# Cross attention: the ones matmuls run over a GpSimd sum of the two key chunks

## The chip, the cores and the metric

The kernel runs on one core of one Trainium2 chip, as a single program. The metric is the time of one execution on the device in microseconds (us). Engines are named as in the profile: PE is TensorE, DVE is VectorE, ACT is ScalarE, POOL is GpSimd, SP is SyncE, and PEld are the weight loads of PE.

## The reference, cut to what matters

Four layers run one after the other over x (128 batches of 32 tokens, 128 features, f32). Each layer has a cross attention to a context of 257 keys per batch, a self attention and a feed forward block. The change is in the cross attentions of layers 1, 2 and 3. That of layer 1 reads:

```python
q = jax.nn.relu(queries @ Wq + bq)
k = jax.nn.relu(keys @ Wk + bk)
v = jax.nn.relu(values @ Wv + bv)
q, k, v = (_split_heads(q), _split_heads(k), _split_heads(v))
scores = jnp.einsum('bhqd,bhkd->bhqk', q, k) / jnp.sqrt(jnp.float32(dk))
attn = jax.nn.softmax(scores, axis=-1)
y = jnp.einsum('bhqk,bhkd->bhqd', attn, v)
return jax.nn.relu(y @ Wo + bo)
```

There are 16 heads of 8 features. Layers 2 and 3 do the same without the relu; layer 2 has no query projection and layer 3 no output projection.

## The kernel before

Three of the twelve stages come from one function, `cross_attention` (L411): the stages of layers 1, 2 and 3, called the first, second and third stage below. Each works through 32 tiles of 128 tokens, that is four batches (b = 0 to 3) of 32 queries. The engines run in program order and meet at semaphores only; the order is written by hand. Each engine has a function `one(r)` for a round r, and a round has eight steps s = 0 to 7. The middle rounds are a loop of two rounds; the first and last ones are written out.

A round works on several tiles at once. In step s PE multiplies the scores of the round's own tile for half a batch (L555) into PSUM banks 0 and 1, which are the only buffer for scores; DVE takes their maximum over the 257 keys (L787) and copies the last key's score (L788), and the scores of the next step wait for that (`max_ready`). For a tile further back, PE computes the scores anew with the keys on the partitions (L560), subtracts the maximum by a matmul (L565), and ACT writes the exponential to `pT` (L706, `exp_ready`). This runs three steps behind: the half batches u = 0 to 4 of the tile before come in steps 3 to 7, and u = 5 to 7 in steps 0 to 2 of the round after. Two buffers of `pT` alternate by batch.

In odd steps (`on_columns`, L611) PE takes one batch of `pT`. The 256 keys other than the last lie in two chunks (c) of 128 on the partitions. For each chunk it multiplies four head groups (g) by the values into bank PV (L620), and four by a matrix of ones into bank SUM (L624), which gives the sum of the probabilities. The profile shows each f32 matmul as two instructions, so a chunk has eight of either. The last key comes by two small matmuls (L606, L608). After batch 3, in step 3, PV and SUM are full: ACT and DVE read them in step 4 (L700, L784). POOL then picks each head's own lanes: a multiplication by a mask (L528), two additions of halves (L534), one more (L538, `lanes_ready`). In step 6 DVE takes the reciprocal of the sum (L828) and multiplies (L830), and ACT adds the bias (L740) for the output matmul (L640 or L642) in step 0 of the next round.

What else is in the way: at step 0 DVE splits the maxima of the tile before into three bf16 parts (L755 to L762), then adds the finished output to x (L770 and L773 or L775, in the third stage L768). At step 2 it normalises the next tile's tokens (L806), for which POOL computes the factor (L513, L515). In the first stage DVE also clears the values from PSUM (L823) in each even step, work that ACT does in the other two (L733). POOL further spreads the queries over head lanes (L505, twice a round: for steps 0 and 4), copies the last keys (L544) and places the last key's values (L521). SP loads the context two tiles ahead.

Of the kernel before, what the change touches and what calls it, by code (L numbers as in the profile page):

```python
# [19 lines left out]
ALU = mybir.AluOpType  # L20
# [3 lines left out]
P = 128  # L24
# [386 lines left out]
def cross_attention(k, q_w, q_b, k_w, k_b, v_w, v_b, o_w, o_b, relu, a):  # L411
# [29 lines left out]
    turned_written, exp_ready = PerTile(k.sig("probs_T_written"), 8), PerTile(k.sig("exp_ready"), 8)  # L441
    last_scores, last_probs = PerTile(k.sig("last_scores"), 1), PerTile(k.sig("last_probs"), 1)
# [16 lines left out]
    ctx, kT, vS, pT, qT, qbd = (a[n] for n in ("ctx", "kT", "vS", "pT", "qT", "qbd"))  # L459
# [5 lines left out]
    vS = vS.rearrange("p n (b c d) -> p n b c d", b=NB, c=2)  # L465
    pT = pT.rearrange("p n (t c q) -> p n t c q", t=4, c=2)
    keys_of = ctx.rearrange("p n (b m) -> p n b m", b=NB)
# [35 lines left out]
    def pool(pool):  # L503
# [4 lines left out]

        def one(r):
            if r.coming:  # L510
                t = r.t + 1
                pool.wait_ge(var.sem, var.at(t, 1))
                pool.tensor_tensor(k.vareps[:, :], k.meanvar[:, 1:2], k.ln_eps[:, :], ALU.add).then_inc(pool_step.sem, 1)  # L513
                pool.wait_ge(pool_step.sem, pool_step.at(t, 1))
                pool.tensor_tensor(k.rstd[:, :], k.vareps[:, :], k.minus_half[:, 0:1], ALU.pow).then_inc(rstd.sem, 1)  # L515
            if r.own:
                pool.wait_ge(q_ready.sem, q_ready.at(r.t, 1))
                pool.wait_ge(turned_written.sem, turned_written.at(r.t + -2, 8))
                spread(r.t, 2)
                pool.wait_ge(read.sem, read.at(r.t, "vlast"))  # L520
                pool.tensor_tensor(vl_own[:, r.t.odd, :].rearrange("p (b t d) -> p b t d", b=NB, t=4),  # L521
                                   bc(vl[:, :].rearrange("p (t d) -> p t d", t=4), 1, NB),
                                   bc(k.c("ident")[:, 64:80].rearrange("p (b t) -> p b t", b=NB), 3, 32), ALU.mult
                                   ).then_inc(vl_ready.sem, 1)
            if r.ended:
                t = r.t + -2
                pool.wait_ge(pv_read.sem, pv_read.at(t, 1))
                pool.tensor_tensor(heads[:, 0, :], heads[:, 0, :], lane_mask, ALU.mult).then_inc(lane_step.sem, 1)  # L528
                pool.wait_ge(sum_read.sem, sum_read.at(t, 1))
# [3 lines left out]
                for n in range(2):  # L533
# [5 lines left out]
                                   ).then_inc(lanes_ready.sem, 1)  # L539
            if r.coming:  # L540
                t = r.t + 1
                pool.wait_ge(loaded[t.odd].sem, loaded[t.odd].at(t))
                pool.wait_ge(read.sem, read.at(r.t, "q" if has_q else "x"))
                pool.tensor_tensor(last_keys[:, :].rearrange("p (b t) -> p b t", b=NB), bc(keys_of[:, t.odd, :, KEYS - 1], 2, 4),  # L544
                                   bc(k.zero4[:, :], 1, NB), ALU.add).then_inc(last_key_kept.sem, 1)
                pool.wait_ge(turned_written.sem, turned_written.at(r.t + -1, 4))
                spread(t, 0)

# [3 lines left out]
    def pe(pe):  # L552
# [58 lines left out]
        def on_columns(r, s):  # L611
            there, t, b = weighted(r, s)
            if there:
# [3 lines left out]
                for c in range(2):  # L617
# [4 lines left out]
                    for g in range(4):  # L622
                        q = slice(32 * g, 32 * g + 32)
                        mm = pe.matmul(SUM[q, cols], k.c("ones")[:, 0:32], pT[:, b % 2, g, c, :], start=False, stop=(c == 1),  # L624
                                       skip_group_check=True)
# [221 lines left out]
def cross_buffers(k):  # L847
    return k.scratch({"ctx": [P, 2, NB * KEYS], "kT": [P, 2, NB * KEYS], "vS": [P, 2, NB * 256], "pT": [P, 2, 1024],
                      "qT": [P, P], "qbd": [P, 2, 512], "negm": [P, 2, P], "last": [P, 2, 16], "last_sum": [P, 16],
# [3012 lines left out]
```

## Time and profile before

| | |
|---|---|
| median of three timed runs | 5199.73 us (5198.51 to 5201.67) |
| span of the profiled execution | 5215.6 us |
| PE busy | 4631.6 us, 89% |
| DVE busy | 3166.8 us, 61% |
| ACT busy | 2151.2 us, 41% |
| POOL busy | 1853.0 us, 36% |
| L624 (ones), 6144 instructions | 308.7 us busy |
| L620 (values), 6144 instructions | 317.9 us busy |
| L706 (exponential), 768 instructions | 458.5 us busy, 597 ns each |

The span lies 15.9 us above the median; that is the distance between the one execution that was profiled and the timed ones. The busy shares are averages over twelve stages of different kinds, so the rows further down come from steady rounds of the three cross attention stages. They run from about 1530 to 2130, 2740 to 3290 and 3760 to 4315 us of the span. The scratch buffers are laid out once for the three stages.

### The profile page before, as it was taken

The page shows a single profiled execution, that of the slowest core. Times are in us where ns is not written, and L with a number is a line of the kernel's source. Part 1 is how long each engine was busy: PE and PEld are TensorE (multiplying, and loading weights), DVE is VectorE, ACT ScalarE, POOL GpSimd, SP SyncE. Part 2 cuts the span into 40 slices and gives each one's busy share as a digit, 9 for nine tenths or more (in the row PEclk, how much of TensorE's full clock was granted, in tenths as well). Part 3 has the DMA queues.
Part 4 walks back from the last instruction along what each step waited for, and adds up shares of the span by engine and source line. Part 5 has one row for each costly group of instructions (what it writes and reads, how often), then busy time and mean ns, then how long its engine had stood idle before and what let it go on. Part 6 is the DMA issues. An engine that isn't in the chain of part 4 may idle for free.

```text
span 5215.6 us, 141331 instructions
## 1 busy us (share of the span) xinstructions
PE 4631.6 (89%) x50169; PEld 3668.8 (70%) x50169; DVE 3166.8 (61%) x9513; ACT 2151.2 (41%) x5339; POOL 1853.0 (36%) x2796
## 2 busy tenths in 40 slices
PE   4999999989989999895929999777899998988999
PEld 3777777779957777674627777665577777875776
DVE  3777777756646666554425666685566657874443
ACT  1444444422224444341214555342255554553333
POOL 2555555521013333344143344791034434430000
PEclk8999999999989999996968999898899998988999
DMA  6000000000001010000220111001211100005666
GB/s 204 18 17 18 18 18 18 18 3 1 2 13 34 28 32 28 1 0 25 66 64 30 32 32 33 1 0 49 61 32 34 32 25 1 0 0 122 143 144 133
DMA packets 112438, 199.72 MB, mean 38 GB/s; under 512 B 13315, under 2 KB 54659, under 8 KB 111259
## 3 DMA queue, kind: packets, MB, share of 16 engines
q1 hardware_dynamic: 108147, 188.67, 13.9%
q0 software_dynamic: 4096, 8.40, 0.6%
q8 instruction: 129, 2.11, 0.2%
q14 instruction: 66, 0.54, 0.0%
HBM read 183.29 MB, written 18.97 MB: 39 GB/s over the span
## 4 chain that ended last, share of the span: by engine, by line
PE 74%; DVE 9%; issue 6%; ACT 4%; POOL 3%; SPq 1%; DMA 1%; another core or an unknown queue 1%; POOLq 1%; DVEq 0%; ACTq 0%
PE psum_banks L555 6%; PE psum_banks L3089 6%; PE psum_banks L3098 5%; PE psum_banks L560 5%; PE psum_banks L620 4%; PE psum_banks L664 4%; PE psum_banks L671 3%; PE psum_banks L1637 3%; PE psum_banks L624 3%; PE psum_banks L1672 2%; PE psum_banks L2117 2%; PE psum_banks L2784 2%; PE psum_banks L1613 2%; ACT scratch L1755 1%; PE psum_banks L2104 1%
## 5 line engine op out<-in xcount | busy, mean ns | idle before, releaser
L787 DVE TENSOR_REDUCE scratch<-psum_banks 128x2 f32<-128x514 f32 x768 | 531.4, 692 | 410.0 <-PE psum_banks L555 406.0
L706 ACT ACTIVATE scratch<-psum_banks 128x512 f32<-128x512 f32 x768 | 458.5, 597 | 490.3 <-PE psum_banks L565 485.0
L560 PE MATMUL psum_banks<-scratch 32*128 32x128 f32 x6144 | 638.5, 309 | 8.2 <-ACT scratch L706 6.1
L555 PE MATMUL psum_banks<-scratch 32*128 32x257 f32 x3072 | 575.4, 440 | 50.3 <-DVE scratch L788 50.2
L560 PEld LDWEIGHTS psum_banks<-scratch 32*128 32x128 f32 x6144 | 475.7, 185 | 17.3 <-ACT scratch L706 8.6
L555 PEld LDWEIGHTS psum_banks<-scratch 32*128 32x128 f32 x3072 | 254.7, 188 | 272.1 <-issue 175.4
L3098 PEld LDWEIGHTS psum_banks<-w_L_ffn_down,scratch 128*128 128x128 f32 (+1 forms) x2560 | 335.3, 193 | 156.3 <-issue 127.3
L3089 PE MATMUL psum_banks<-scratch,w_L_ffn_up 128*128 128x512 f32 (+1 forms) x752 | 381.1, 602 | 8.4 <-DVE scratch L3276 8.4
L3276 DVE TENSOR_TENSOR scratch<-scratch 128x512 f32<-128x512 f32 x304 | 210.3, 692 | 268.4 <-ACT scratch L3142 233.9
L3142 ACT ACTIVATE scratch<-psum_banks 128x512 f32<-128x512 f32 x320 | 190.7, 597 | 430.1 <-PE psum_banks L3089 430.0
L565 PE MATMUL psum_banks<-shift_T,own_batch 32*128 32x128 bf16 x3072 | 350.9, 214 | 0.0
L3098 PE MATMUL psum_banks<-w_L_ffn_down,scratch 128*128 128x128 f32 (+1 forms) x2560 | 342.3, 277 | 9.6 <-DVE scratch L3276 9.6
L620 PE MATMUL psum_banks<-scratch 128*32 128x128 f32 x6144 | 317.9, 279 | 1.5 <-ACT scratch L706 1.5
L624 PE MATMUL psum_banks<-scratch,consts 128*32 128x128 f32 x6144 | 308.7, 273 | 0.0
L1755 ACT ACTIVATE scratch<-psum_banks,scratch 128x258 f32<-128x258 f32 x512 | 238.0, 471 | 98.6 <-DVE scratch L1840 97.8
L513 POOL TENSOR_TENSOR ln_vareps<-ln_meanvar,ln_eps 128x1 f32<-128x1 f32 x96 | 18.2, 189 | 719.3 <-DVE ln_meanvar L797 719.3
L728 ACT ACTIVATE scratch<-psum_banks,c_L_xattn_bk 128x256 f32<-128x256 f32 x384 | 182.1, 474 | 221.4 <-PE psum_banks L671 221.0
L1534 POOL TENSOR_TENSOR scratch<-scratch 128x512 f32<-128x512 f32 x256 | 268.8, 1050 | 0.0
L1613 PE MATMUL psum_banks<-scratch 128*128 128x257 f32 x1024 | 267.0, 383 | 1.3 <-ACT scratch L1772 0.8
L1637 PE MATMUL psum_banks<-scratch 128*128 128x512 f32 x512 | 247.7, 605 | 11.4 <-ACT scratch L1765 10.7
L1613 PEld LDWEIGHTS psum_banks<-scratch 128*128 128x128 f32 x1024 | 179.7, 190 | 55.6 <-issue 39.9
L521 POOL TENSOR_TENSOR scratch<-scratch,consts 128x512 f32<-128x512 f32 x96 | 100.6, 1048 | 305.9 <-DVE scratch L814 208.3
(496 smaller groups left out, 12244.0 us busy)
## 6 DMA issues: line engine op xcount, KB each, us to landing
scratch<-route_T SPq DMA_DIRECT2D x136, 512.0 KB, 7.5
scratch<-in_ctx SPq DMA_DIRECT2D x99, 514.0 KB
scratch<-in_ctx_rows SPq DMA_DIRECT2D x130, 128.0 KB, 2.1
scratch<-route_T SPq DMA_DIRECT2D x8, 1024.0 KB, 9.1
expert_rows<-in_ctx SPq DMA_DIRECT2D x10, 512.0 KB, 17.4
scratch<-expert_rows SPq DMA_DIRECT2D x16, 192.0 KB, 2.7
expert_out<-scratch SPq DMA_DIRECT2D x16, 192.0 KB, 2.1
w_L_ffn_up<-in_L_ffn_up SPq DMA_DIRECT2D x1, 2992.0 KB
```

The source lines that it names most:

```text
L555: return pe.matmul(S[:, g % 2, :], qbd[q, t.odd, (s // 2) * P:(s // 2 + 1) * P], kT_of[q, t.odd, s // 2, :], start=True, stop=True)
L560: return pe.matmul(W[:, g % 2, c * P:(c + 1) * P], kT_of[q, t.odd, b, c * P:(c + 1) * P], qbd[q, t.odd, b * P:(b + 1) * P], start=True, st ...
L565: return pe.matmul(W[:, g % 2, c * P:(c + 1) * P], own_batch[q, b:b + 1].to_broadcast([32, P]), shiftT[q, t.odd, :], start=False, stop=Tru ...
L620: pe.matmul(PV[q, cols], vS[:, t.odd, b, c, q], pT[:, b % 2, g, c, :], start=False, stop=(c == 1), skip_group_check=True)
L624: mm = pe.matmul(SUM[q, cols], k.c("ones")[:, 0:32], pT[:, b % 2, g, c, :], start=False, stop=(c == 1), skip_group_check=True)
L706: act.activation(pT[:, b % 2, 2 * h:2 * h + 2].rearrange("p t c q -> p t (c q)"), W, ACT.Exp).then_inc(exp_ready.sem, 1)
L787: dve.tensor_reduce(parts[:, r.t.odd, 2 * h:2 * h + 2, 0, b], S, X_AXIS, ALU.max, negate=True)
L1613: mm = pe.matmul(S[:, t, 0:KEYS], qa[:, t, b * P:(b + 1) * P], a["zT"][:, b % 2, :], start=True, stop=True, skip_group_check=True)
L1637: mm = pe.matmul(PV[:, :], zk_of[:, b, c, :], a["pT"][:, c, :], start=(c == 0), stop=(c == 1))
L1755: ins = act.activation(a["p"][:, 4 * (b % 2) + t, :], S[:, t, 0:W], ACT.Exp, bias=a["negm"][:, u:u + 1], accum_out=a["rs"][:, u:u + 1])
L3089: mm = pe.matmul(U(u, o)[0:rows(c), :], up_cols(c, o), x, start=True, stop=True)
L3098: mm = pe.matmul(Y[g % 2][:, i * P:(i + 1) * P], a["h"][0:rows(c), u % 3, i * P:(i + 1) * P], down[0:rows(c), c, :], start=(c == 0 and i = ...
```

## The change

A new buffer `pF` (two of 512 columns) and a new semaphore. For each half batch u POOL adds the two key chunks of `pT` into `pF` once the exponential is written (`fold`, one instruction of 128x256 f32 for two head groups; eight for a tile). The ones matmuls of a batch run once over `pF`, behind all matmuls over the values, and wait for the batch's second fold. POOL's other work keeps its order; the eight folds are put between it, one per step.

```diff
+        def fold(r, s):
+            there, t, u = behind(r, s)
+            if there:
+                b, h = divmod(u, 2)
+                two = slice(2 * h, 2 * h + 2)
+                pool.wait_ge(exp_ready.sem, exp_ready.at(t, u + 1))
+                pool.tensor_tensor(pF[:, b % 2, two, :], pT[:, b % 2, two, 0, :], pT[:, b % 2, two, 1, :], ALU.add
+                                   ).then_inc(folded.sem, 1)
+
         def one(r):
+            fold(r, 0)
+            fold(r, 1)
             if r.coming:
                 t = r.t + 1
                 pool.wait_ge(var.sem, var.at(t, 1))
...
                 spread(r.t, 2)
+            fold(r, 2)
+            fold(r, 3)
+            if r.own:
                 pool.wait_ge(read.sem, read.at(r.t, "vlast"))
...
+            fold(r, 4)
             if r.ended:
                 t = r.t + -2
                 pool.wait_ge(pv_read.sem, pv_read.at(t, 1))
                 pool.tensor_tensor(heads[:, 0, :], heads[:, 0, :], lane_mask, ALU.mult).then_inc(lane_step.sem, 1)
+            fold(r, 5)
+            if r.ended:
+                t = r.t + -2
                 pool.wait_ge(sum_read.sem, sum_read.at(t, 1))
...
                 pool.tensor_tensor(lanes.rearrange("p n (b q) -> p n b q", b=NB), halves[:, :, :, 0], halves[:, :, :, 1], ALU.add
                                    ).then_inc(lanes_ready.sem, 1)
+            fold(r, 6)
             if r.coming:
...
                 spread(t, 0)
+            fold(r, 7)
...
-                    for g in range(4):
-                        q = slice(32 * g, 32 * g + 32)
-                        mm = pe.matmul(SUM[q, cols], k.c("ones")[:, 0:32], pT[:, b % 2, g, c, :], start=False, stop=(c == 1),
-                                       skip_group_check=True)
+                pe.wait_ge(folded.sem, folded.at(t, 2 * b + 2))
+                for g in range(4):
+                    q = slice(32 * g, 32 * g + 32)
+                    mm = pe.matmul(SUM[q, cols], k.c("ones")[:, 0:32], pF[:, b % 2, g, :], start=False, stop=True,
+                                   skip_group_check=True)
                 mm.then_inc(pv_done.sem, 1)
```

## Rows read from the trace of the kernel before

**Rows 1.** Busy us by stretch: PE, PEld, DVE, ACT, POOL, then PEclk, DMA, GB/s.
```profile
1800.00:1817.76 17.76, 16.60 (x307) 13.20 (x307) 11.78 (x38) 8.49 (x19) 6.51 (x10) 1.00 0.09 30
...
2900.00:2916.00 16.00, 16.00 (x312) 12.72 (x308) 10.36 (x33) 9.22 (x22) 6.48 (x10) 1.00 0.11 33
...
4000.00:4016.00 16.00, 16.00 (x310) 12.88 (x306) 10.17 (x31) 9.47 (x22) 6.54 (x10) 1.00 0.10 33
```

**Rows 2.** Timeline, first stage: start us, us, engine line [idle before <-releaser].
```profile
1801.63 0.60 ACT L706 ACTIVATE scratch<-psum_banks 128x512 f32<-128x512 f32 x1 [1.31 <-PE psum_banks L565]
...
1802.34 0.18 DVE L760 TENSOR_TENSOR scratch<-scratch,shift_high 128x16 f32<-128x16 f32 x1
...
1804.67 0.18 PEld L555 LDWEIGHTS psum_banks<-scratch 32*128 32x128 f32 x1 [0.25 <-DVE scratch L788]
...
1811.15 0.48 PE L555 MATMUL psum_banks<-scratch 32*128 32x257 f32 x1
...
1817.28 0.29 DVE L830 TENSOR_TENSOR scratch<-scratch 128x128 f32<-128x128 f32 x1
...
1818.30 0.48 PE L555 MATMUL psum_banks<-scratch 32*128 32x257 f32 x1 [1.16 <-DVE scratch L788]
```

**Rows 3.** Timeline, second stage, from step 5 to the next round.
```profile
2903.96 0.48 PE L555 MATMUL psum_banks<-scratch 32*128 32x257 f32 x1
...
2904.70 1.41 POOL L534 TENSOR_TENSOR scratch<-scratch 128x256 f32<-128x256 f32 x2
...
2904.89 0.60 ACT L706 ACTIVATE scratch<-psum_banks 128x512 f32<-128x512 f32 x1
...
2906.27 0.72 POOL L538 TENSOR_TENSOR scratch<-scratch 128x256 f32<-128x256 f32 x1 [0.16 <-POOL scratch L534]
...
2907.28 0.94 DVE L828 RECIPROCAL scratch<-scratch 128x128 f32<-128x128 f32 x1
...
2908.34 0.29 DVE L830 TENSOR_TENSOR scratch<-scratch 128x128 f32<-128x128 f32 x1
...
2909.61 0.48 PE L555 MATMUL psum_banks<-scratch 32*128 32x257 f32 x1
```

**Rows 4.** Timeline, second stage, two neighbouring groups in step 5.
```profile
2905.07 0.40 PE L624 MATMUL psum_banks<-scratch,consts 128*32 128x128 f32 x8
...
2905.29 0.40 PE L620 MATMUL psum_banks<-scratch 128*32 128x128 f32 x8
```

**Rows 5.** Timeline, three stretches in which POOL and DVE run at once.
```profile
3315.28 1.04 POOL L936 TENSOR_TENSOR scratch<-scratch,consts 128x512 f32<-128x512 f32 x1 [1.15 <-PE psum_banks L1085]
3315.46 0.94 DVE L1267 TENSOR_TENSOR scratch<-scratch,consts 128x64 f32<-128x64 f32 x1
...
3323.54 0.23 DVE L1267 TENSOR_TENSOR scratch<-scratch,consts 128x64 f32<-128x64 f32 x1
...
3816.40 0.21 POOL L544 TENSOR_TENSOR scratch<-scratch,zero 128x16 f32<-128x16 f32 x1 [0.87 <-ACT scratch L723]
3816.57 0.61 POOL L505 TENSOR_TENSOR scratch<-scratch,consts 128x256 f32<-128x256 f32 x1
3816.89 0.44 DVE L830 TENSOR_TENSOR scratch<-scratch 128x128 f32<-128x128 f32 x1
```

**Rows 6.** Timeline, third stage: scores of step 5 and of the next round.
```profile
4006.38 0.48 PE L555 MATMUL psum_banks<-scratch 32*128 32x257 f32 x1
...
4012.25 0.48 PE L555 MATMUL psum_banks<-scratch 32*128 32x257 f32 x1
```

**Rows 7.** Timeline, second stage, steps 0 to 2 of the round.
```profile
2910.53 0.60 ACT L706 ACTIVATE scratch<-psum_banks 128x512 f32<-128x512 f32 x1 [0.91 <-PE psum_banks L565]
...
2911.35 0.17 DVE L760 TENSOR_TENSOR scratch<-scratch,shift_high 128x16 f32<-128x16 f32 x1
...
2913.13 0.15 DVE L788 COPY scratch<-psum_banks 128x2 f32<-128x2 f32 x1
...
2913.60 0.48 PE L555 MATMUL psum_banks<-scratch 32*128 32x257 f32 x1
```

More of the change, by code:

```diff
@@ L441, in cross_attention @@
     turned_written, exp_ready = PerTile(k.sig("probs_T_written"), 8), PerTile(k.sig("exp_ready"), 8)
+    folded = PerTile(k.sig("key_halves_folded"), 8)
     last_scores, last_probs = PerTile(k.sig("last_scores"), 1), PerTile(k.sig("last_probs"), 1)
@@ L458, in cross_attention @@
     bo = k.rows(o_b, P) if has_o else None
-    ctx, kT, vS, pT, qT, qbd = (a[n] for n in ("ctx", "kT", "vS", "pT", "qT", "qbd"))
+    ctx, kT, vS, pT, pF, qT, qbd = (a[n] for n in ("ctx", "kT", "vS", "pT", "pF", "qT", "qbd"))
     negm, last, last_sum, last_p, last_pT, last_keys, vl, vl_own, sum_own, rest = (
@@ L466, in cross_attention @@
     pT = pT.rearrange("p n (t c q) -> p n t c q", t=4, c=2)
+    pF = pF.rearrange("p n (t q) -> p n t q", t=4)
     keys_of = ctx.rearrange("p n (b m) -> p n b m", b=NB)
@@ L848, in cross_buffers @@
     return k.scratch({"ctx": [P, 2, NB * KEYS], "kT": [P, 2, NB * KEYS], "vS": [P, 2, NB * 256], "pT": [P, 2, 1024],
-                      "qT": [P, P], "qbd": [P, 2, 512], "negm": [P, 2, P], "last": [P, 2, 16], "last_sum": [P, 16],
+                      "pF": [P, 2, 512], "qT": [P, P], "qbd": [P, 2, 512], "negm": [P, 2, P], "last": [P, 2, 16], "last_sum": [P, 16],
                       "last_p": [P, P], "last_pT": [P, 2, P], "last_keys": [P, 16], "vl": [P, P], "vl_own": [P, 2, 512],
```

## Prediction, made before the changed kernel ran

> **What bounds the kernel now.** The change touches the three cross attention stages alone, so I read one steady round (one tile of 128 tokens, eight steps) of each. First the busy table by stretch [rows 1]: in the second and third stage PE is busy all of 16.00 us, in the first 16.60 of 17.76 us, at a granted clock of 1.00; POOL is busy about 6.5 us in each. So the second and third stage are bound by PE, and in the first PE waits for something. Then the timeline. In the first stage the first scores matmul (L555) of a round sat idle for 1.16 us and that of step 2 for 0.25 us, both until DVE's L788 [rows 2]: there DVE ends last in two steps of eight. The scores have one buffer (banks 0 and 1), so L555 of every step waits for the maximum (L787, L788) of the step before, and whatever is ahead of that maximum in DVE's program comes between. In the second stage that path has little room: the reciprocal L828 starts 0.29 us after POOL's L538, which it needs (2906.27 + 0.72 = 2906.99 to 2907.28), then L830, L787 and L788 follow, and the next round's L555 comes at 2909.61 [rows 3].
>
> **What is removed.** Of 32 ones matmuls of a tile (L624) 16 go, one group of eight instructions in each odd step. The two groups of a step start 0.22 us from their neighbours (2905.07 to 2905.29) [rows 4], so an odd step of PE is 0.22 us shorter where PE ends last: 0.88 us per tile at most. What is kept of it is decided step by step below. The weight loads of the removed group go with it; they lie beside the matmuls.
>
> **What is added on POOL.** Eight additions of 128x256 f32 per tile. POOL's instructions of this shape took 0.61 us (L505, both operands broadcast) [rows 5] and 0.72 us (L538, two full operands from two regions) [rows 3]; the fold has two full operands, so I take 0.72 us and keep 0.61 us as the lower end. The upper end is the 1.04 us of a 128x512 form [rows 5]; I give it little, as half that width is what the fold has. POOL's work becomes 6.5 + 5.8 = 12.3 us of a 16 us round, so POOL doesn't bound by its sum, but it works in program order, and the folds stand in front of work that others wait for: fold 1 ahead of L513 and L515 (DVE's L806 waits), folds 4 and 5 ahead of L534 and L538 (DVE's L828 waits, and behind it the maximum of step 7 and so PE), fold 6 ahead of L544 and L505 (the query spread, for which step 0 waits). Fold 1 ends just as the variance comes, and the spread then ends before the later start of the next round: I cost both at nothing, and at 0.72 us a round each if that cover is gone. No DMA is moved.
>
> **The wait that PE gets.** Ahead of the ones matmuls PE waits for the second fold of its batch; behind that wait stand the next step's scores. The exponential that feeds this fold was issued a whole step earlier, about 2 us, against 0.72 us of fold: hidden, except for fold 6, which comes behind L538. It ends 5.3 us after the start of step 5 by the chain below, when PE has a stall in any case. A wait that is met already I take at 0; its bound is the 0.12 us between L828's end and L830, two instructions tied by a signal [rows 3].
>
> **The chain through L538, second stage.** From the start of step 5 (L555, 2903.96): the exponential L706 ends at 2904.89 + 0.60, which is +1.53; a signal 0.08 (between 0 and the 0.12 above); fold 5 0.72, so +2.33. Fold 4 is no term: L534 starts at 2904.70 now, right behind L528; 0.72 us later is 2905.42, and fold 5 can't start before 2905.57. Then L534 twice and L538: 1.57 from start to start and 0.72, so +4.62. A signal, 0.08, and L828 starts at +4.70; L830 1.06 later, at +5.76 [rows 3]; the next L555 follows L830 by 1.02 (1817.28 to 1818.30, where PE does wait for DVE) [rows 2]: +6.78. Now it is 2909.61 - 2903.96 = 5.65. So this stretch grows by 1.13 us, and the shorter steps 5 and 7 give nothing. In the third stage it is 4012.25 - 4006.38 = 5.87 now [rows 6], so it grows by 0.91 us. In the first stage L830 starts at 1817.28 - 1811.15 = 6.13 already [rows 2], later than 5.76: no loss, but no gain in step 7 either.
>
> **Two instructions at one time.** DVE's L830, two operands from SBUF, takes 0.29 us alone [rows 3]; once it started 0.32 us behind the start of POOL's L505 and took 0.44 us [rows 5]. L1267 takes 0.23 us where no POOL operation of that kind runs, and 0.94 us where it started 0.18 us behind POOL's L936 of 1.04 us. Both ends fit one reading: DVE's instruction goes ahead when about 0.15 us of POOL's is left (3816.57 + 0.61 - 0.15 = 3817.03, plus 0.29 is 3817.32, seen 3817.33; 3315.28 + 1.04 - 0.15 + 0.23 = 3316.40, seen 3316.40). In the cross attention stages POOL is idle now while DVE splits the maxima at step 0 (L755, L760, L762). Fold 0 takes that place.
> By the Trainium skill (SBUF — State Buffer, Who interferes with whom) a VectorE instruction with two SBUF inputs contends with a GpSimd instruction that reads SBUF, and the later one is shut out for the whole instruction. Taken to the fold's very end, that would make each loss below 0.15 us larger, some 15 to 25 us in all; the rows above show the release earlier, so the sum goes by them.
> Second stage: the exponential of step 0 ends at 2911.13, fold 0 runs from 2911.21 to 2911.93; L760 wants 2911.35 and gets 2911.78: 0.43 us late. L788 of step 1 then ends at 2913.28 + 0.43 = 2913.71 and L555 of step 2 comes 0.05 behind it, at 2913.76 for 2913.60 now [rows 7]. So this stretch loses 0.16 us where 0.22 would be gained. I take the same for the third stage. First stage: fold 0 from 1802.31 to 1803.03, L760 wants 1802.34 and gets 1802.88: 0.54 us, all of it on the path, as L555 of step 2 waits for DVE there [rows 2].
> The same for L830. In the second and third stage fold 6 ends at +5.34, L544 starts, L505 0.17 behind it [rows 5], from 5.51 to 6.12, and L830 at 5.76 gets 5.97: 0.2 us; as POOL's neighbours start a little early I take 0.12. In the first stage fold 7 starts at about 6.0 to 6.1 and L830 at 6.13: between 0 and 0.55, taken as 0.40, since the fold comes first by these sums.
>
> **The sum.** Step 3 is bound by PE in all stages and keeps its 0.22 us. Per round: second stage +0.16 - 0.22 + 1.13 + 0.12 = +1.19; third +0.16 - 0.22 + 0.91 + 0.12 = +0.97; first +0.54 - 0.22 + 0.40 = +0.72. Rounds that have a tile of their own and two behind it are 30, and 29 of them are followed by another: 29 x (1.19 + 0.97 + 0.72) = 83.5 us. The last rounds of a stage have no scores, and there a fold stands between an exponential and the last ones matmuls: 1 us a stage, from the 0.72 us and two signals. In all +87 us. The profiled execution's span would be 5215.6 + 87 = 5302.6 us; it was 15.9 us above the median of the timed runs (5199.73), and I keep that distance: **5287 us**, 1.7% slower.
>
> **Rivals.**
> The forecast: chance 0.60.
> *DVE isn't held up* (the folds fall beside L760 and L830, or their operands don't meet): the chain alone. Second stage -0.22 - 0.22 + 1.13 = +0.69, third +0.47, first -0.22; 29 x 0.94 = 27, with the last rounds 30: 5230 us. For it: the fold starts only 0.03 to 0.14 us ahead of L760. Against: [rows 5]. Chance 0.20.
> *Faster: PE keeps everything*, because L538 doesn't come late: 30 x 0.88 x 2 in the second and third stage and 30 x 0.22 in the first, 59 us: 5141 us. It decides at L828: true if folds 4 and 5 together push L538 by less than the 0.29 us of room. For it: PE's busy time is the bound in two stages of three [rows 1]. Against: fold 5 alone takes twice the room. Chance 0.06.
> *Losses and gains cancel*, where the fold takes 0.61 us, DVE isn't held up and the met wait is free: within 10 us of now. Chance 0.06.
> *The folds are dearer* (nearer 1.04 us, or PE's and POOL's reads of the same buffer meet): above 5308 us; at 1.04 us the chain and the hold-up grow by some 0.3 us each, 29 x 3 x 0.6 = 52 us more. Chance 0.08.
>
> **Range and chances.** With 0.61 us in place of 0.72 the forecast falls by some 17 us, with no hold-up as well to about 5220; a longer signal or a fold 0.1 us dearer brings it to some 5308. So 5220 to 5308. A run of this kernel can tell 0.2%, about 10 us, from no change. Faster by more 0.06, within it 0.07, slower 0.87.
>
> **What the profile would show.** L624 halves to 3072 instructions; the fold's line shows 768 POOL instructions with a mean near 0.72 us; L828 gets an idle time released by L538 in the second and third stage; L760's time grows from 0.17 to some 0.6 us; L555 at the start of a round waits about 1 us for L788 in all three stages; PE's busy share falls below 95% in the second and third stage. If L760 keeps 0.17 us the second mechanism is wrong, and if L555 shows no wait for L788 in the second stage the chain is.

## The result and the profile after

The changed kernel took 5326.68 us (median of 4 runs, 5317.06 to 5333.48), 1.0242 times the time of before, with an interval of 1.023 to 1.0254. The forecast was 5287 us with a range up to 5308: slower it is, but by 127 us instead of 87. The profiled execution's span is 5331.7 us. The span of before (5215.6 us) had a routing stage without any change in it at 351.5 us that took some 334 us in this and the later profiles; that is about the distance between that span and its median, and so the medians differ by more than the spans.

The three cross attention stages took 606.1, 560.2 and 560.1 us from their first to their last instruction and now take 648.7, 619.3 and 589.6: +42.6, +59.1 and +29.5, in all 131. By the forecast's working they would have grown by some 22, 35.5 and 29. So the third stage's total came as forecast, and 44 us more than forecast lie in the first and second (40 by the medians: 127 for 87). All line numbers are those of the kernel that ran: the scores are now L577 (L555 before), the fold L517, the halves L554 (L534), the last lane addition L558 (L538), the reciprocal L851 (L828), the output multiplication L853 (L830), the maximum L810 and the copy behind it L811 (L787, L788), the split's subtraction L783 (L760).

From the page of the changed kernel, the busy line and two of the costliest groups:

```profile
PE 4645.4 (87%) x47097; PEld 3636.6 (68%) x47097; DVE 3251.6 (61%) x9513; ACT 2160.2 (41%) x5339; POOL 2390.5 (45%) x3564
...
L517 POOL TENSOR_TENSOR scratch<-scratch 128x256 f32<-128x256 f32 x768 | 559.1, 728 | 555.0 <-ACT scratch L729 554.3
...
L577 PE MATMUL psum_banks<-scratch 32*128 32x257 f32 x3072 | 596.9, 450 | 161.1 <-DVE scratch L811 157.8
```

PE has 3072 instructions less and yet more busy time than before (4631.6 us), and its mean granted clock fell from 0.941 to 0.928. The scores wait 158 us for DVE's copy of the last key's score.

The busy table by stretch of the changed kernel (columns as in [rows 1]; the eighth is the granted clock): two stretches of the first stage, two of the second, one of the third, then a long step 0 of the second stage, and last the ends of the three stages, after their last scores:

```profile
1833.00:1851.00 18.00, 17.12 (x275) 13.14 (x275) 11.77 (x35) 8.10 (x17) 11.85 (x18) 0.91 0.09 29
1851.00:1869.00 18.00, 15.85 (x275) 12.32 (x275) 12.50 (x37) 8.50 (x18) 11.59 (x19) 1.00 0.09 29
2894.00:2911.00 17.00, 15.70 (x273) 12.02 (x273) 10.82 (x34) 9.02 (x21) 11.63 (x19) 1.00 0.10 31
2911.00:2929.00 18.00, 17.09 (x273) 12.98 (x273) 10.88 (x34) 9.39 (x21) 11.68 (x18) 0.91 0.09 29
4088.33:4105.33 17.00, 15.70 (x275) 12.08 (x275) 11.05 (x32) 9.59 (x22) 12.10 (x18) 1.00 0.10 31
...
2930.16:2934.00 3.84, 3.84 (x28) 2.96 (x28) 2.29 (x9) 0.71 (x2) 0.72 (x1) 0.56 0.00 0
2934.00:2936.00 2.00, 2.00 (x55) 1.68 (x56) 1.31 (x6) 1.35 (x3) 0.34 (x1) 1.00 0.00 0
...
2131.00:2169.90 38.90, 28.89 (x352) 20.43 (x342) 9.73 (x23) 9.57 (x18) 16.97 (x23) 0.55 0.01 1
3334.00:3367.00 33.00, 29.68 (x350) 21.22 (x350) 7.37 (x19) 8.93 (x18) 13.95 (x19) 0.54 0.00 1
4391.60:4424.00 32.40, 22.64 (x349) 15.98 (x349) 8.59 (x19) 9.69 (x18) 17.11 (x23) 0.71 0.00 1
```

Against [rows 1]: PE is no longer busy through the second and third stage, and the clock, 1.00 in all three rows of before, is 0.91 in some stretches. Rounds differ now: in the first stage about every other one is some 0.5 us longer than its neighbour, in the second nine of some 28 are longer by about 1 us, in the steady third stage none. The long ones have their extra time in steps 0 and 1, where the clock falls towards the lower of its two levels, 1.2 GHz (a clock of 0.50), and comes back to 1.00 within the round. The last rounds of the first two stages run near 0.50 for most of their length. Those of the second stage before (a stretch of the same kind of work; same columns) had the full clock until the last matmuls:

```profile
3261.00:3282.00 21.00, 17.88 (x396) 13.96 (x392) 5.82 (x18) 8.46 (x16) 3.39 (x4) 1.00 0.01 2
```

The 350 instructions of the changed kernel take 11.8 us more of PE's time than the 396 of this row.

The timeline of the second stage of the changed kernel, from step 5 to step 0 of the next round, in a stretch at full clock (answers to [rows 3] and [rows 7]):

```profile
2887.44 0.48 PE L577 MATMUL psum_banks<-scratch 32*128 32x257 f32 x1
...
2888.36 0.60 ACT L729 ACTIVATE scratch<-psum_banks 128x512 f32<-128x512 f32 x1
...
2889.04 0.72 POOL L517 TENSOR_TENSOR scratch<-scratch 128x256 f32<-128x256 f32 x1 [0.23 <-ACT scratch L729]
2889.72 1.41 POOL L554 TENSOR_TENSOR scratch<-scratch 128x256 f32<-128x256 f32 x2
2891.21 0.73 POOL L558 TENSOR_TENSOR scratch<-scratch 128x256 f32<-128x256 f32 x1
...
2891.97 0.95 DVE L851 RECIPROCAL scratch<-scratch 128x128 f32<-128x128 f32 x1 [1.35 <-POOL scratch L558]
2893.05 0.47 DVE L853 TENSOR_TENSOR scratch<-scratch 128x128 f32<-128x128 f32 x1
...
2894.24 0.48 PE L577 MATMUL psum_banks<-scratch 32*128 32x257 f32 x1 [1.14 <-DVE scratch L811]
...
2896.01 0.72 POOL L517 TENSOR_TENSOR scratch<-scratch 128x256 f32<-128x256 f32 x1 [1.92 <-ACT scratch L729]
...
2896.04 0.72 DVE L783 TENSOR_TENSOR scratch<-scratch,shift_high 128x16 f32<-128x16 f32 x1
```

From scores to scores it is 2894.24 - 2887.44 = 6.80 us, for a forecast of 6.78 and 0.12 of hold-up. The reciprocal waits 1.35 us for L558, the multiplication takes 0.47 us instead of 0.29, and the split's subtraction 0.72 instead of 0.17.

### The profile page after: what moved, and what is told of

The parts are those of the page before. It is cut to its first block, busy times and chain, and to the rows that moved or that the text cites. A ratio compares the mean times of both kernels' runs of the same rounds, so it can differ in the third digit from the quotient of the medians.

```text
span 5331.7 us, 136796 instructions
## 1 busy us (share of the span) xinstructions
PE 4645.4 (87%) x47097; PEld 3636.6 (68%) x47097; DVE 3251.6 (61%) x9513; ACT 2160.2 (41%) x5339; POOL 2390.5 (45%) x3564
## 4 chain that ended last, share of the span: by engine, by line
PE 54%; issue 15%; POOL 14%; DVE 10%; ACT 4%; SPq 1%; POOLq 1%; DMA 1%; DVEq 1%; ACTq 0%
PE psum_banks L3112 6%; PE psum_banks L3121 5%; POOL scratch L517 5%; PE psum_banks L1660 3%; PE psum_banks L577 3%; PE psum_banks L1695 2%; PE psum_banks L2140 2%; PE psum_banks L582 2%; PE psum_banks L2807 2%; POOL scratch L554 2%; PE psum_banks L1636 2%; POOL scratch L545 2%; PE psum_banks L694 1%; PE psum_banks L687 1%; ACT scratch L1778 1%
## 5 line engine op out<-in xcount | busy, mean ns | idle before, releaser
L517 POOL TENSOR_TENSOR scratch<-scratch 128x256 f32<-128x256 f32 x768 | 559.1, 728 | 555.0 <-ACT scratch L729 554.3
L810 DVE TENSOR_REDUCE scratch<-psum_banks 128x2 f32<-128x514 f32 x768 | 530.8, 691 | 378.1 <-PE psum_banks L577 376.6
L577 PE MATMUL psum_banks<-scratch 32*128 32x257 f32 x3072 | 596.9, 450 | 161.1 <-DVE scratch L811 157.8
L582 PE MATMUL psum_banks<-scratch 32*128 32x128 f32 x6144 | 670.8, 321 | 6.9 <-ACT scratch L729 4.7
L577 PEld LDWEIGHTS psum_banks<-scratch 32*128 32x128 f32 x3072 | 267.4, 193 | 400.0 <-DVE scratch L811 247.1
L582 PEld LDWEIGHTS psum_banks<-scratch 32*128 32x128 f32 x6144 | 500.9, 194 | 21.7 <-ACT scratch L729 8.8
L587 PE MATMUL psum_banks<-shift_T,own_batch 32*128 32x128 bf16 x3072 | 362.3, 221 | 0.0
L642 PE MATMUL psum_banks<-scratch 128*32 128x128 f32 x6144 | 261.0, 290 | 0.7 <-ACT scratch L729 0.7
L959 POOL TENSOR_TENSOR scratch<-scratch,consts 128x512 f32<-128x512 f32 x128 | 142.8, 1126 | 168.2 <-PE psum_banks L1103 130.8
L1863 DVE TENSOR_REDUCE scratch<-psum_banks 128x2 f32<-128x516 f32 x256 | 176.7, 690 | 39.2 <-PE psum_banks L1636 34.6
```

The source lines that it names most:

```text
L517: pool.tensor_tensor(pF[:, b % 2, two, :], pT[:, b % 2, two, 0, :], pT[:, b % 2, two, 1, :], ALU.add).then_inc(folded.sem, 1)
L577: return pe.matmul(S[:, g % 2, :], qbd[q, t.odd, (s // 2) * P:(s // 2 + 1) * P], kT_of[q, t.odd, s // 2, :], start=True, stop=True)
L582: return pe.matmul(W[:, g % 2, c * P:(c + 1) * P], kT_of[q, t.odd, b, c * P:(c + 1) * P], qbd[q, t.odd, b * P:(b + 1) * P], start=True, st ...
L587: return pe.matmul(W[:, g % 2, c * P:(c + 1) * P], own_batch[q, b:b + 1].to_broadcast([32, P]), shiftT[q, t.odd, :], start=False, stop=Tru ...
L810: dve.tensor_reduce(parts[:, r.t.odd, 2 * h:2 * h + 2, 0, b], S, X_AXIS, ALU.max, negate=True)
```

## The experiments

The kernel before took 5197 to 5199 us beside them. "Rounds" are means over a stage's steady rounds (the fifth to the twenty-ninth), first, second, third stage, from the first scores of a round to those of the next; before they are 17.71, 16.07 and 16.15 us, in the changed kernel 18.78, 17.75 and 17.08. "The last rounds" is the stretch from a stage's last scores to its end: 29.5, 29.5 and 29.0 us before, 39.3, 40.2 and 32.8 after. Times of single steps are medians, so that a few rounds at a fallen clock don't move them.

**Each half of the change alone.** e1 has PE's half, without folds; the sums are left out.

```diff
-                    for g in range(4):   # for each chunk
-                        mm = pe.matmul(SUM[q, cols], k.c("ones")[:, 0:32], pT[:, b % 2, g, c, :], start=False, stop=(c == 1), ...)
+                for g in range(4):
+                    mm = pe.matmul(SUM[q, cols], k.c("ones")[:, 0:32], k.c("ones"), start=False, stop=True, ...)
```

> PE's part of the change alone on the kernel before: 16 ones matmuls a tile in place of 32, no fold, no new wait. They run over a constant, so the sum of the probabilities is left out and the output is not the attention's. If the removed matmuls lie on the path where PE ends last (the prediction's 0.22 us a step): 0.88 us a round in the second and third stage, 0.22 us in the first, 31 x 1.76 + 30 x 0.22 = 61 us less than before, 5139 us (5130 to 5150), and steps 1, 5 and 7 of the second stage at 1.65 us where 1.87 us were seen. If they were hidden beside something else: 5200 us within 10.

Measured: 5145.64 us, ratio 0.9896 (0.9879 to 0.9913); rounds 17.61, 15.24 and 15.29. e2 has POOL's half: the folds of the changed kernel, with the 32 ones matmuls of before and no wait of PE for a fold (ACT waits for them before it writes the buffer again).

```diff
-                pe.wait_ge(folded.sem, folded.at(t, 2 * b + 2))
...
-                    mm = pe.matmul(SUM[q, cols], k.c("ones")[:, 0:32], pF[:, b % 2, g, :], start=False, stop=True, ...)
+                        mm = pe.matmul(SUM[q, cols], k.c("ones")[:, 0:32], pT[:, b % 2, g, c, :], start=False, stop=(c == 1), ...)
...
+                    act.wait_ge(folded.sem, folded.at(t, 2 * b - 2))
```

> POOL's part alone: the eight folds run as in the changed kernel, the ones matmuls stay 32 a tile over the probabilities, and PE waits for no fold (ACT waits for the folds before it overwrites their source, which is met long before). If the loss comes by what the folds hold up (L538 late, then DVE's reciprocal; DVE's two operand instructions late): as the changed kernel (5327 us) plus 90 x 0.22 us for step 3, less up to 20 us if a shorter idle time of PE keeps its clock up: 5325 to 5347 us. If it is PE's wait for the folds that costs: about 5200 to 5215 us.

Measured: 5324.59 us, ratio 1.0246 (1.0227 to 1.0266); rounds 19.24, 17.64 and 17.31. So the folds cost 127 us by standing on POOL, and with them there the shorter work of PE brings nothing on balance (5326.68 with it): it takes 0.58 us off the three stages' rounds together, some 17 us, and the last rounds, at 39.3, 40.2 and 32.8 us, are 20 us longer than in e2. e1 and e2 also show what each half does to the last rounds. From the busy tables of e1 (second and third stage), then of e2 (all three):

```profile
3221.30:3250.00 28.70, 24.29 (x350) 17.91 (x350) 7.05 (x19) 9.06 (x17) 4.49 (x5) 0.67 0.01 1
...
4223.90:4246.00 22.10, 16.87 (x348) 12.67 (x348) 6.38 (x17) 9.06 (x17) 4.46 (x5) 1.00 0.01 2
```

```profile
2144.20:2174.40 30.20, 19.45 (x408) 15.04 (x408) 9.96 (x23) 9.57 (x18) 16.91 (x23) 0.92 0.01 2
3336.40:3366.60 30.20, 19.44 (x408) 15.03 (x408) 9.97 (x23) 9.57 (x18) 16.90 (x23) 0.91 0.01 2
4387.00:4419.00 32.00, 21.77 (x405) 16.41 (x405) 8.78 (x20) 9.57 (x18) 16.87 (x23) 0.79 0.00 1
```

With folds and all ones matmuls the last rounds take 30.2 us in the first two stages, 0.7 more than before, as forecast (1 us a stage), at a clock of 0.91 to 0.92. In e1, with no fold at all, the same 348 to 350 instructions need 16.87 us at 1.00 in the third stage and 24.29 us at 0.67 in the second, and the last rounds take 27.4 and 34.6 us (32.6 at 0.69 in the first stage). So the folds alone cost the last rounds of the first two stages little, the lighter work of PE alone 3 and 5 us, by the clock, and both together 10 to 11 at a clock near 0.55: PE has less to do there, and the folds stand between its groups.

In the steady second stage, too, the clock fell only with both halves. With the folds alone PE stands idle for 32.5 of 450 us, the rounds are even (17.62 to 17.67) and the clock stays at 1.00; in the changed kernel, where PE has less to do in the same order, it stands idle for 40.2 us at 0.97. The busy rows of e2, then of the changed kernel:

```profile
2850.00:3300.00 450.00, 417.46 (x7800) 330.19 (x7792) 285.85 (x843) 239.26 (x537) 310.20 (x460) 1.00 0.10 30
```

```profile
2850.00:3300.00 450.00, 409.82 (x6930) 313.44 (x6921) 287.18 (x835) 238.27 (x534) 308.65 (x457) 0.97 0.10 31
```

In the first stage the clock falls in e2 as well (a mean of 0.95 from 1600 to 2100 us in both kernels).

**The clock in the steady rounds.** e3 adds two matmuls of 128x256 at the end of step 7, just ahead of PE's longest stall; they land in the bank of the values. Their weights are a spare tile that is set to zero when the kernel starts, but the attention's values come out altered, so only its time is used here.

```diff
                 mm.then_inc(pv_done.sem, 1)
+                if s == 7 and r.own:
+                    for _ in range(2):
+                        pe.matmul(PV[:, 0:2 * P], k.X[:, TILES, :], k.const[:, 0:2 * P], start=False, stop=True, ...)
```

> The changed kernel with two added 128x256 f32 matmuls with zero weights (some 0.8 us) on PE at the end of step 7, into the stall that it has there in each round. If the half clock after that stall is what the prediction missed in the steady rounds: no half clock there in the first and second stage, 14 x 0.52 + 8 x 1.05 = 16 us and some less of the outliers, 5305 to 5312 us; the last rounds keep theirs. If the clock falls for another reason, or the stall itself is the loss: 5327 us within 5, or more by what the added matmuls take.

Measured: 5302.31 us, ratio 1.0198 (1.0179 to 1.0217). f4 does the same into columns that hold nothing yet.

```diff
-                        pe.matmul(PV[:, 0:2 * P], k.X[:, TILES, :], k.const[:, 0:2 * P], start=False, stop=True, ...)
+                        pe.matmul(PV[:, 2 * P:4 * P], k.c("ident"), k.const[:, 0:2 * P], start=True, stop=True, ...)
```

> The changed kernel with two 128x256 f32 matmuls into a part of PSUM that nobody reads (columns of batches 2 and 3, overwritten at the next batch's start) at the end of step 7; nothing else is changed, and the computation is whole. As e3_filler: no half clock in the steady rounds, 5300 to 5310 us, if the idle time is what lowers the clock; 5327 us within 5 if not.

Measured: 5297.9 us, ratio 1.0187 (1.017 to 1.0204); the rounds of both are alike, 18.39, 17.41 and 17.09 in f4. Its busy table, first and second stage:

```profile
1833.00:1851.00 18.00, 16.40 (x279) 12.47 (x278) 12.53 (x38) 8.17 (x18) 11.75 (x18) 1.00 0.10 29
...
2911.00:2929.00 18.00, 17.23 (x291) 13.17 (x292) 11.32 (x33) 9.40 (x21) 12.17 (x18) 1.00 0.09 29
```

More work on PE made the kernel faster by 24 to 29 us, at a clock of 1.00 where it was 0.91. f4's last rounds have the work of the changed kernel's but for one more pair of added matmuls, and took 34.6, 34.6 and 35.7 us at clocks of 0.75, 0.71 and 0.67, where the changed kernel's took 39.3, 40.2 and 32.8 us at 0.56, 0.53 and 0.70: longer where the clock is lower. h1 adds such matmuls in the odd steps of the last rounds as well.

```diff
+                if not r.own and b < 3:
+                    for _ in range(2 + 2 * (b == 2)):
+                        pe.matmul(PV[:, (2 + (b == 2)) * P:4 * P], k.c("ident"), k.const[:, 0:(1 + (b < 2)) * P], start=True, ...)
```

> The changed kernel with f4's two added matmuls at the end of step 7 and, new, some in the odd steps of the last rounds (two 128x256 each behind batches 0 and 1, four 128x128 behind batch 2), where no scores are left to keep TensorE at work; the whole computation is kept. In the changed kernel the stretch from a stage's last scores to its end takes 39.3, 40.2 and 32.8 us (29.5, 29.5 and 29.0 before) at a granted clock of 0.54 to 0.71, and 34.7, 34.5 and 35.7 in f4. Theory: it is the clock that lengthens it, since the predicted length was 30.5; then the clock stays near 0.9 there, the three stretches fall to 30 to 31.5 and the time to 5280 to 5290 us, which is the prediction's sum with the clock kept up. Rival: it is the folds, which stand between each exponential and the ones matmuls there; then the clock rises and the stretches stay at 34 to 36, and the time at 5293 to 5305.

Measured: 5306.87 us, ratio 1.0209 (1.0195 to 1.0223), 9 us over f4. The filling failed: halfway through the second stage's last rounds the clock fell all the same, and the added work then ran at a lower clock (two neighbouring rows of its busy table, us as in [rows 1]):

```profile
3317.10:3320.10 3.00, 2.31 (x35) 1.56 (x37) 0.27 (x1) 0.60 (x1) 2.92 (x5) 1.00 0.00 0
3320.10:3323.10 3.00, 3.00 (x30) 1.81 (x32) 1.53 (x2) 1.00 (x2) 1.12 (x2) 0.65 0.00 0
```

In the first stage the clock did stay up until the last ones matmuls, and the last rounds still took 34.6 us, which reads like the rival (it is the folds). But the added matmuls are five groups of 1.13 to 1.16 us there, 5.7 us; if all of that lies on the path, which is an estimate, the rest is 28.9 us. f2, described below, shows the same without added work: it has the folds and the shorter sums, in another order on POOL, and in its first stage the clock happened to stay up. The last rounds of the first stage of h1, then of f2:

```profile
2115.89:2150.49 34.60, 23.92 (x380) 17.37 (x380) 10.70 (x23) 9.69 (x18) 17.26 (x23) 0.90 0.01 2
```

```profile
2115.27:2144.00 28.73, 18.47 (x352) 13.41 (x352) 10.28 (x23) 9.57 (x18) 17.40 (x23) 0.93 0.01 1
```

PE's same 352 instructions take 28.7 us here and 39.3 in the changed kernel at 0.56. The length follows the clock in the other runs with folds and shorter sums as well: 28.3 us at 0.94 (f3, third stage), 31.0 at 0.76 and 34.6 at 0.64 (f1, second and first stage). So it is the clock, and not the folds on the path, that lengthens the last rounds of the first two stages; that the changed kernel's own order would come to 28.9 us too is the estimate from h1, not a measurement.

**The two ways in which folds delay DVE.** e4 takes the split out of the folds' way: it runs ahead of step 0's maximum, not behind it.

```diff
+                if s == 0 and r.turned:
+                    last_key_and_parts(r)
                 if r.own:
                     dve.wait_ge(scores_written.sem, scores_written.at(r.t, s + 1))
...
-                if s == 0 and r.turned:
-                    last_key_and_parts(r)
```

> The changed kernel with DVE's split of the maxima (the lines of L778 to L785 of the changed kernel) ahead of the maximum of step 0 in place of behind it, so that fold 0 no longer runs beside it. If POOL's fold holds up DVE's two operand additions: the first of the two (0.61 us mean in the changed kernel) is back at 0.18 us, steps 0 and 1 together take 4.1 us or less in the first stage (5.3 now, half clock included), 3.8 in the second (4.35), 3.7 in the third (3.98), 29 x (0.7 to 1.2 + 0.5 + 0.25) = 42 to 57 us less than 5327: 5270 to 5285 us. If DVE is late there for another reason: 5327 us within 10.

Measured: 5284.61 us, ratio 1.0176 (1.0154 to 1.0198), 42 us below the changed kernel; steps 0 and 1 together 4.04, 3.86 and 3.70 us, against 5.42, 4.35 and 3.97 in the changed kernel. (Its rounds are 18.27, 17.23 and 16.81: the clock still falls in some of the first two stages.) f1 takes the folds out of the chain through L558: on POOL fold 4 stands behind the mask, the halves and L558 follow, then folds 5 and 6, and the last key's values (`vl_own`, L537 after) wait until just before fold 7.

```diff
-            if r.own:
-                pool.wait_ge(read.sem, read.at(r.t, "vlast"))
-                pool.tensor_tensor(vl_own[:, r.t.odd, :]..., ALU.mult).then_inc(vl_ready.sem, 1)
-            fold(r, 4)
...
                 pool.tensor_tensor(heads[:, 0, :], heads[:, 0, :], lane_mask, ALU.mult).then_inc(lane_step.sem, 1)
-            fold(r, 5)
+            fold(r, 4)
...
                                    ).then_inc(lanes_ready.sem, 1)
+            fold(r, 5)
             fold(r, 6)
...
                 spread(t, 0)
+            if r.own:
+                pool.wait_ge(read.sem, read.at(r.t, "vlast"))
+                pool.tensor_tensor(vl_own[:, r.t.odd, :]..., ALU.mult).then_inc(vl_ready.sem, 1)
             fold(r, 7)
```

> The changed kernel with POOL's program in another order: the lane mask ahead of fold 4, the two halves and L538's addition (L558 of the changed kernel) ahead of fold 5, and the last key's values behind the query spread. Every operation stays. If L538 behind fold 5 is what holds up the round: steps 5 to 7 together go from 6.84 us to 5.4 to 5.8 us in the second and third stage (5.2 and 5.4 where PE alone binds, up to 0.5 more where the output's multiplication meets a POOL operation), nothing in the first, and with the shorter stall the half clock of the second stage goes: 29 x (1.2 + 1.2) + 8 = 78 us less, 5240 to 5260 us. If the folds hold up the round elsewhere: 5327 us within 10.

Measured: 5226.95 us, ratio 1.0047 (1.003 to 1.0064); steps 5 to 7 together 5.41 and 5.52 us in the second and third stage, 6.88 in the changed kernel. 100 us of the 127 go with an order on POOL, more than expected; the second and third stage fell below before (15.96 and 15.73), and only the first stage kept its loss (18.91). f2 is f1 with e4's split, that is both diffs.

> The order of f1_pool_order and the early split of e4_split_first together. If the two are separate losses their gains add: 42 us below f1_pool_order, 5195 to 5220 us. If one covers the other: within 15 us of the better of the two.

Measured: 5219.07 us, ratio 1.0038 (1.0024 to 1.0052); the gains don't add up, as step 0 takes 2.82 us in the second stage (2.21 in e4). f3 also gives the output multiplication (L853 after) to POOL, ahead of `vl_own`.

```diff
+            if r.ended:
+                t = r.t + -2
+                pool.wait_ge(sums_ready.sem, sums_ready.at(t, 1))
+                pool.wait_ge(heads_ready.sem, heads_ready.at(t, 0))
+                pool.tensor_tensor(out_sum[:, 0, :], lanes[:, 0, :], out_sum[:, 1, :], ALU.mult).then_inc(out_normed.sem, 1)
...
-                    dve.tensor_tensor(out_sum[:, 0, :], lanes[:, 0, :], out_sum[:, 1, :], ALU.mult).then_inc(out_normed.sem, 1)
```

> As f2_order_split, and the multiplication of the output by the reciprocal (L853 of the changed kernel, two operands from SBUF on DVE) runs on POOL behind the query spread, so that it can't be held up by a POOL operation and is off DVE's way to the maximum of step 7. If what is left of the loss is that hold-up: PE binds again in the second and third stage, 15.3 us a round as in e1_ones_once, and 16.8 to 17.2 in the first: 5115 to 5150 us, below the kernel before (about 5200). If POOL, now with some 12.8 us of work a round, becomes the bound: 5180 to 5220 us.

Measured: 5244.18 us, ratio 1.0087 (1.007 to 1.0104), 94 us above the expected range and 24 above the rival's. Step 7 fell to 2.63, 1.66 and 1.66 us as meant, but step 0 rose to 3.38, 3.38 and 3.29. Its timeline, second stage, DVE's split and POOL's work at its side:

```profile
3072.86 0.18 DVE L784 TENSOR_TENSOR scratch<-scratch 128x16 f32<-128x16 f32 x1
3072.93 1.05 POOL L571 TENSOR_TENSOR scratch<-scratch,consts 128x512 f32<-128x512 f32 x1
3072.96 1.05 DVE L788 CAST shift_high<-scratch 128x16 bf16<-128x16 f32 x1
...
3073.94 1.41 POOL L518 TENSOR_TENSOR scratch<-scratch 128x256 f32<-128x256 f32 x2
3074.05 0.66 DVE L789 TENSOR_TENSOR scratch<-scratch,shift_high 128x16 f32<-128x16 f32 x1
...
3074.74 0.65 DVE L790 CAST shift_middle<-scratch 128x16 bf16<-128x16 f32 x1
...
3075.41 0.17 DVE L791 TENSOR_TENSOR scratch<-scratch,shift_middle 128x16 f32<-128x16 f32 x1
```

Three instructions of 0.17 to 0.18 us are held, one by `vl_own` (L571) and two by the folds (L518). So g1 moves `vl_own` behind fold 2 of the next round, and nothing else.

```diff
             fold(r, 2)
+            if r.turned:
+                t = r.t + -1
+                pool.wait_ge(read.sem, read.at(t, "vlast"))
+                pool.tensor_tensor(vl_own[:, t.odd, :]..., ALU.mult).then_inc(vl_ready.sem, 1)
             fold(r, 3)
...
-            if r.own:
-                pool.wait_ge(read.sem, read.at(r.t, "vlast"))
-                pool.tensor_tensor(vl_own[:, r.t.odd, :]..., ALU.mult).then_inc(vl_ready.sem, 1)
             fold(r, 7)
```

> As f3_order_split_mult, with GpSimd's spreading of the last key's values (vl_own) moved behind fold 2 of the next round, where the values matmuls that read it are still some four steps away. Theory: f3's step 0 of 3.3 to 3.4 us was the early split's first cast held by this spreading for 1.05 us (until 3072.93 plus 1.05); without it step 0 falls to 2.2 to 2.4, rounds to 15.5 to 15.8 in the second and third stage and about 17 in the first, so 5140 to 5190 us, below both kernels. Rival: folds 7 and 0, which stand back to back there (1.41 us), hold the split by as much; step 0 stays over 3 us and the time at 5215 to 5245.

Measured: **5138.01 us**, ratio 0.9875 (0.9856 to 0.9894), 2 us below its range: the change's two halves, in another order and with the output multiplication on POOL, beat both kernels. Rounds 16.89, 15.28 and 15.45. Its timeline, second stage, steps 6 and 7:

```profile
2911.31 0.72 POOL L559 TENSOR_TENSOR scratch<-scratch 128x256 f32<-128x256 f32 x1
...
2911.91 0.70 DVE L819 TENSOR_REDUCE scratch<-psum_banks 128x2 f32<-128x514 f32 x1 [0.89 <-PE psum_banks L584]
...
2912.59 0.94 DVE L858 RECIPROCAL scratch<-scratch 128x128 f32<-128x128 f32 x1
2913.05 0.48 PE L584 MATMUL psum_banks<-scratch 32*128 32x257 f32 x1
...
2914.75 0.47 PE L584 MATMUL psum_banks<-scratch 32*128 32x257 f32 x1
```

Here L559 (L558 after) ends before DVE wants it, the reciprocal follows the maximum without a wait, and the next scores come 1.70 us after those of step 7, with no idle time. g2 is g1 without its folds, with the 32 ones matmuls.

```diff
-            fold(r, 0)
-            fold(r, 1)
...   # and so on to fold(r, 7)
-                pe.wait_ge(folded.sem, folded.at(t, 2 * b + 2))
...
-                    mm = pe.matmul(SUM[q, cols], k.c("ones")[:, 0:32], pF[:, b % 2, g, :], start=False, stop=True, ...)
+                        mm = pe.matmul(SUM[q, cols], k.c("ones")[:, 0:32], pT[:, b % 2, g, c, :], start=False, stop=(c == 1), ...)
```

> g1 without its folds: the ones matmuls run over both chunks again, and only the order on GpSimd, the early split and the multiplication on GpSimd differ from the kernel before. Theory: TensorE, at 1.87 us in its bare odd steps, bounds the rounds at some 16 us in the second and third stage, and the first stage's step 7 (3.11 before) falls to about 2: 5150 to 5200 us, above g1 by up to 30, since the folds then take 0.22 us off each odd step. Rival: the folds cost DVE more than they save TensorE even in this order; then it is below g1, at 5110 to 5150.

Measured: 5185.49 us, ratio 0.9973 (0.9964 to 0.9983); rounds 17.13, 16.07 and 16.15. In this order the folds and the shorter sums bring 47 us (5185.5 to 5138.0), more than the 30 expected at most, although the last rounds are longer with them: 34.8, 31.6 and 32.2 us in g1 at clocks of 0.64 to 0.74, against 29.8, 29.8 and 29.1 in g2. g3 is g1 with the multiplication left on DVE, that is without f3's diff.

> g1 with the multiplication of the outputs left on VectorE, that is f2_order_split with the spreading of the last key's values moved behind fold 2. f2 took 5219 with step 0 at 2.27 in the third stage and 2.69 in the first. If the multiplication ahead of step 7's maximum is what still keeps this kernel at the time of the one before: 5180 to 5215, above g1. If it costs nothing there: the same as g1 within 10 us.

Measured: 5173.0 us, ratio 0.9957 (0.9943 to 0.9972), below its expected range by 7 and 35 above g1; the first stage keeps 17.86 a round, with 3.28 in step 7.

## Why the prediction was wrong in size, and where it was right

- *What bounds it, and what is removed:* right. e1 takes 0.83 and 0.86 us off a round of the second and third stage, for 0.88 at most by the forecast. In the first, where DVE ends last, step 3 gives the 0.22 us (2.12 to 1.90), but the mean round gains 0.10 alone, as the clock falls in a few rounds.
- *The fold, 0.72 us:* right, 0.728 over 768 instructions. So the rival of dearer folds is out, although the time lies where it put it. PE's wait for a fold is nearly hidden: the ones matmuls have 8.2 us of idle time in all, some 6 of it behind fold 6 of the second stage, the one that the forecast excepted.
- *The chain through L538:* right, 6.80 for 6.78 and 0.12 of hold-up; the reciprocal came 0.17 us sooner than forecast, and the multiplication was held by 0.18. The fold is ahead of L554, the reciprocal waits for L558, and f1, which moves the folds behind L558, takes 1.4 to 1.5 us off these three steps. The rival in which PE keeps everything fell with the same row.
- *Two instructions at one time:* right. The groups of instructions of the first, second and third stage have the split's subtraction at 612, 581 and 647 ns, forecast some 0.6 us, so the rival without hold-up (5230 us) is out, and e4 gains from moving the split:

```profile
L783 DVE TENSOR_TENSOR scratch<-scratch,shift_high 128x16 f32<-128x16 f32 x32 | 19.6, 612 | 1.1
...
L783 DVE TENSOR_TENSOR scratch<-scratch,shift_high 128x16 f32<-128x16 f32 x32 | 18.6, 581 | 1.1
...
L783 DVE TENSOR_TENSOR scratch<-scratch,shift_high 128x16 f32<-128x16 f32 x32 | 20.7, 647 | 1.1
```

  In the timeline above the fold ends at 2896.01 + 0.72 = 2896.73 and L783, of 0.17 us, at 2896.76: it went ahead 0.14 us before the fold's end, for 0.15 by the forecast. By the rule of the Trainium skill (SBUF — State Buffer, Who interferes with whom), which shuts the later one out for the whole instruction, L783 would have ended at 2896.90; the measurement decides.
- *The sum per round:* +0.72, +1.19 and +0.97 were forecast. f4, in which the clock stays at 1.00, has 18.39, 17.41 and 17.09 where before had 17.71, 16.07 and 16.15: +0.68, +1.34, +0.94, together 2.96 for 2.88. At an undisturbed clock the sum was right, step by step in the first stage: 0.51, -0.22 and 0.43 us in steps 0 and 1, step 3 and step 7, for 0.54, -0.22 and 0.40. Only the second stage was 0.15 low, as steps 0 and 1 there took 4.30 us in f4 where 4.15 follows from the forecast.
- *What failed: the clock was taken as given.* The prediction read 1.00 in [rows 1], costed each stall of PE at its own length, and put the last rounds at "1 us a stage, from the 0.72 us and two signals". After PE's longer stall the clock fell in some rounds, in the second stage only where the sums were shorter too (e2): the first stage's rounds came out at +1.07 and the second's at +1.68, that is 0.39 and 0.34 us over f4's, 29 x 0.73 = 21 us, which f4 takes back by two matmuls a round. The last rounds grew by 9.8, 10.7 and 3.8 us instead of 1 each, 21 us more; e1 and e2 show for the first two stages that neither the folds nor the lighter sums alone lengthen them so, and f2, with both, that at a clock of 0.93 they take 28.7 us, a little less than before. So a fold on the path costs about what the forecast gave it (0.7 us in e2); what the term of 1 us a stage lacked was the fallen clock. With what the sum itself was low, 29 x (2.96 - 2.88) = 2 us, that is 21 + 21 + 2 = 44 us, the amount missed in the profiled execution. That the third stage's total agrees is in part luck: its steady rounds came out a little low, its last rounds 2.8 us high.
- Which rounds lose their clock, why every other one in the first stage and none in the steady third, stays open, and so does why f2 kept its clock in one stage's last rounds. The third stage's 3.8 us go with the clock too (28.3 us at 0.94 in f3, 32.8 at 0.70 in the changed kernel), but e2, with the folds alone, has 3 of them at 0.79, so there the folds may take part in bringing the clock down.

The Trainium skill (TensorE: Matmul & The Clock Gate, What's actually happening) calls the lower clock the default state, which activity lifts. The rows agree in kind: beside the same folds, 350 instructions in the second stage's last rounds went with 0.54 and 408 with 0.91 (e2). They don't in every stage: with 352 instructions f2 kept 0.93 in the first.

## What to carry to other kernels

Work given to an idle engine costs what stands behind it in that engine's order: the same change cost 127 us in one order of POOL's and DVE's work and brought 47 in another (with the output multiplication moved to POOL as well), so follow each moved instruction to the one that waits next, and put it behind the steps on which others wait. An instruction can also lengthen another engine's: DVE's subtraction of 0.17 us took about 0.6 beside a fold, so look at what DVE does in the stretch that POOL's new work falls into. And where PE's work is made lighter or a stall longer, read the granted clock of that stretch, the ends of loops above all, before the saved matmuls are counted as gain.

## What the runs showed of the hardware beyond the forecast

- Lighter work made TensorE slower: in the second stage's last rounds 396 instructions took 17.88 us at a clock of 1.00, and 350 took 29.68 us at 0.54. At 0.93 the 352 of f2's first stage took 18.47 us. Two matmuls more a round (f4) brought the whole kernel 29 us.
- DVE's conversion of 128x16 from f32 to bf16, which has one operand, is held up by POOL as the instructions with two are: 1.05 us beside `vl_own`, 0.65 beside a fold, 0.17 alone. Its release comes at the same point: L571 ends at 3072.93 + 1.05 = 3073.98 and the cast at 3074.01. The reciprocal was not held: 0.95 us beside a fold, 0.94 alone.
